# Paddings, masks and row copies in the opening of a two-layer transformer kernel

### What is the reference?

```python
x = x + L0_attn(layernorm(x), gamma, beta, w_qkv)      # causal, 16 heads of 16
x = x + L0_ffn(layernorm(x), w_gate, w_up, w_down)     # 256 -> 704 -> 256, silu, fp4 blocks of 16
x = x + L1_attn(layernorm(x), Wq, bq, ..., Wo, bo)     # causal band of 64 keys, 16 heads of 16
x = x + L1_ffn(layernorm(x), w_gate, w_up, w_down)     # 256 -> 768 -> 256, int weights / 127
# per core: x is 512 x 256 f32
# attention: softmax(mask(q @ k.T * hd**-0.5)) @ v for each head
# fp4: w / (block max / 6) rounded to {0, .5, 1, 1.5, 2, 3, 4, 6}, times the scale
```

### What was edited?

On GpSimd `masks.2` goes behind the first low part of the transposed weights, `masks.3` to the end of the second half's quantisation, and the ones for the second chunk's keys are written by GpSimd and no more by VectorE. VectorE forms both affine inputs before both low parts of `w0`. ScalarE splits `w0.1` before it pads q. The twelve row copies of stage 0 are no longer all issued by SyncE: the four of the high parts are issued by ScalarE behind its own `qk.0.0` and `qk.0.1`, on semaphores of their own.

```diff
 ORDERS = {
     "PE":
-warm.11@0 tp.0.0@4 warm.5@0 tp.0.1@1 warm.8@0 qk.0.0@0 ...
+warm.10@0 tp.0.0@4 warm.3@0 tp.0.1@1 warm.12@0 qk.0.0@0 ...
     "ACT":
-kpad.1.1 w0.0 qpad.1.0 w0.1 tp.0.0 tp.0.1 qpad.1.1 qk.0.0 kpad.1.0 wq.0.4 v.0 qk.0.1 tpa.1.1 tpa.1.0 tp.1.1 tp.1.0
+kpad.1.1 w0.0 w0.1 tp.0.0 tp.0.1 qpad.1.0 qpad.1.1 qk.0.0 rowsh.0.0 rowsh.0.1 kpad.1.0 wq.0.4 v.0 qk.0.1 rowsh.0.2
+rowsh.0.3 tpa.1.1 tpa.1.0 tp.1.1 tp.1.0
     "DVE":
-kpad.0.1 kpad.0.0 st.0.0 ag.0.0 ln.0.0.0 st.0.1 ag.0.1 ln.0.1.0 ln.0.0.1 w0.0 ln.0.1.1 tp.0.0 tp.0.1 w0.1 tp.0.1
-tp.0.0 st.1.1 ...
+kpad.0.0 st.0.0 ag.0.0 ln.0.0.0 st.0.1 ag.0.1 ln.0.1.0 ln.0.0.1 ln.0.1.1 tp.0.0 tp.0.1 w0.0 w0.1 tp.0.0
+tp.0.1 st.1.1 ...
     "Pool":
-masks.0 qpad.0.0 masks.1 ln.0.0.0 ln.0.1.0 masks.2 qpad.0.1 ln.1.1.0 wq.0.3 ln.1.0.0 masks.3 wq.0.7 tp.1.0 tp.1.1
-wq.1.3 wt.0.0 wq.1.7 wt.0.1 ...
-... hq.2.3.7 ln.3.0.0 bo.2
+masks.0 qpad.0.0 masks.1 ln.0.0.0 ln.0.1.0 kpad.0.1 qpad.0.1 ln.1.1.0 wq.0.3 ln.1.0.0 wq.0.7 tp.1.0 tp.1.1
+wq.1.3 wt.0.0 masks.2 wq.1.7 wt.0.1 ...
+... hq.2.3.7 masks.3 ln.3.0.0 bo.2
     "SP":
-xload.0 wload.0 xload.1 wload.1 rows.0.0 rows.0.1 rows.0.0 rows.0.1 rows.0.2 rows.0.2 rows.0.3 rows.0.3 negmax.0.0
+xload.0 wload.0 xload.1 wload.1 rows.0.0 rows.0.1 rows.0.2 rows.0.3 negmax.0.0
...
-                    for n in (1, 2) if step in begun else (0,):
+                    for n in (1, 2) if step in begun or i == 0 else (0,):
...
+                elif kind == "kpad":
+                    pool.memset(k_rows[step[2]][:, :, 0:HS].bitcast(F32), 1.0).then_inc(sems["k_padded_later"], 1)
...
                         pe.wait_ge(*at(f"rows_in{g}", ("rows", i, g)))
+                        if i == 0:
+                            pe.wait_ge(*at(f"rows_high{g}", ("rowsh", 0, g)))
...
+                elif kind == "rowsh":
+                    g = step[2]
+                    c = g // 2
+                    act.wait_ge(*at(k_padding(0, c), ("kpad", 0, c)))
+                    act.wait_ge(*at("q_padded0", ("qpad", 0, c)))
+                    act.wait_ge(*at("qk_hi", ("qk", 0, c)))
+                    dst = rows[c][0:KX:KX // HD, heads_of(g), :, 0:HS].rearrange("d h w n -> d (h w) n")
+                    src = qk[c][g % 2 * GH * HD:(g % 2 + 1) * GH * HD, 0:3:2, :]
+                    act.dma_start(dst.bitcast(F32), src.bitcast(F32)).then_inc(sems[f"rows_high{g}"], 16)
```

More of the change, by code:

```diff
@@ L131 @@
     "PE": """
-warm.11@0 tp.0.0@4 warm.5@0 tp.0.1@1 warm.8@0 qk.0.0@0 v.0@4 qk.0.1@2 warm.3@3 tp.1.1@7 tp.1.0@4 warm.5@3 max.0.0.0@1
+warm.10@0 tp.0.0@4 warm.3@0 tp.0.1@1 warm.12@0 qk.0.0@0 v.0@4 qk.0.1@2 warm.3@3 tp.1.1@7 tp.1.0@4 warm.5@3 max.0.0.0@1
 max.0.0.1@5 max.0.1.0@2 max.0.1.1@0 wt.0.0@3 wt.0.1@7 negmax.0.0@6 max.0.2.0@5 max.0.2.1@2 negmax.0.1@4 qk.1.0@1
@@ new lines @@
+rowsh.0.3 tpa.1.1 tpa.1.0 tp.1.1 tp.1.0 wt.0.0 wt.0.1 wload.2 negmax.0.0 wth.0.0 negmax.0.1 wq.1.4 qk.1.0 negmax.0.2
+wth.0.1 qk.1.1 exp.0.0.0 exp.0.0.1 wt.1.0 exp.0.1.0 wth.1.0 wq.2.4 pv.0.0.1 wt.1.1 wload.3 exp.0.2.0 exp.0.1.1 wth.1.1
+bload.0 pv.0.1.1 negmax.0.3 exp.0.2.1 wt.2.0 negmax.1.0 bload.1 wload.4 wth.2.0 wq.3.4 pv.0.2.1 wt.2.1 exp.0.3.0
+wth.2.1 exp.0.3.1 bsplit.0 bsplit.1 v.1 pv.0.3.1 wt.3.0 wth.3.0 negmax.1.1 exp.1.0.0 exp.1.0.2 exp.1.0.1 wt.3.1
+wload.5 exp.1.0.3 wq.4.4 negmax.1.2 exp.1.1.0 wth.3.1 exp.1.1.1 pv.1.0.3 exp.1.1.2 exp.1.1.3 wt.4.0 xq.1.0.4 exp.1.2.0
@@ new lines @@
+exp.1.2.2 pv.1.1.3 wth.4.0 tpF.1.0 negmax.1.3 wq.5.4 exp.1.2.1 exp.1.2.3 xq.1.1.4 u.1.0 u.1.1 exp.1.3.0 pv.1.2.3
+exp.1.3.1 exp.1.3.2 exp.1.3.3 tpF.1.1 hq.1.0.4 pv.1.3.3 wt.4.1 wth.4.1 hq.1.1.4 wt.5.0 u.1.2 wth.5.0 wt.5.1 u.1.3
+hT.1.0 wth.5.1 xq.2.0.4 hT.1.1 tpF.2.0 hq.1.2.4 hq.1.3.4 xq.2.1.4 u.2.0 hT.1.2 u.2.1 hT.1.3 tpF.2.1 biases.0 hq.2.0.4
+u.2.2 tp.2.0 tp.2.1 hq.2.1.4 u.2.3 qk.2.0 hT.2.0 qk.2.1 hT.2.1 hq.2.2.4 hq.2.3.4 hT.2.2 hT.2.3 negmax.2.0 negmax.2.1
+exp.2.0.0 exp.2.0.1 tp.3.0 tp.3.1 exp.2.1.0 negmax.2.2 qk.3.0 exp.2.1.1 negmax.2.3 qk.3.1 pv.2.0.1 exp.2.2.0 pv.2.1.1
@@ L173 @@
+exp.2.2.1 exp.2.3.0 pv.2.2.1 negmax.3.0 exp.2.3.1 pv.2.3.1 negmax.3.1 exp.3.0.0 tpO.2.0 tpO.2.1 exp.3.0.1 negmax.3.2
+pv.3.0.3 exp.3.1.0 negmax.3.3 exp.3.1.1 tpF.3.0 pv.3.1.3 exp.3.2.0 exp.3.2.1 exp.3.3.0 exp.3.3.1 tpF.3.1 pv.3.2.3
+pv.3.3.3 c.3.0 tpO.3.0 c.3.1 tpO.3.1 h1.3.0 c.3.2 h1.3.1 c.3.3 c.3.4 h1.3.2 tpF.4.0 tpF.4.1 h1.3.3 c.3.5 h1.3.4 c.4.0
+c.4.1 h1.3.5 h1.4.0 c.4.2 h1.4.1 c.4.3 h1.4.2 c.4.4 h1.4.3 c.4.5 h1.4.4 h1.4.5
 """,
     "DVE": """
-kpad.0.1 kpad.0.0 st.0.0 ag.0.0 ln.0.0.0 st.0.1 ag.0.1 ln.0.1.0 ln.0.0.1 w0.0 ln.0.1.1 tp.0.0 tp.0.1 w0.1 tp.0.1
@@ L176 @@
-tp.0.0 st.1.1 wq.0.0 ag.1.1 st.1.0 wq.0.1 ln.1.1.0 ag.1.0 wq.0.2 qk.0.0 vpad.0 ln.1.0.0 wq.1.0 ln.1.1.1 ln.1.0.1
+kpad.0.0 st.0.0 ag.0.0 ln.0.0.0 st.0.1 ag.0.1 ln.0.1.0 ln.0.0.1 ln.0.1.1 tp.0.0 tp.0.1 w0.0 w0.1 tp.0.0
+tp.0.1 st.1.1 wq.0.0 ag.1.1 st.1.0 wq.0.1 ln.1.1.0 ag.1.0 wq.0.2 qk.0.0 vpad.0 ln.1.0.0 wq.1.0 ln.1.1.1 ln.1.0.1
 wq.1.1 wq.0.5 qk.0.1 wq.1.2 wq.0.6 max.0.0.0 max.0.0.1 max.0.1.0 max.0.1.1 max.0.2.0 max.0.2.1 wq.1.5 qk.1.0 wq.1.6
@@ L199 @@
     "Pool": """
-masks.0 qpad.0.0 masks.1 ln.0.0.0 ln.0.1.0 masks.2 qpad.0.1 ln.1.1.0 wq.0.3 ln.1.0.0 masks.3 wq.0.7 tp.1.0 tp.1.1
-wq.1.3 wt.0.0 wq.1.7 wt.0.1 wq.2.3 wt.1.0 wq.2.7 wt.1.1 wq.3.3 out.0.0 out.0.1 wt.2.0 wt.2.1 wq.3.7 bsplit.0 out.0.2
+masks.0 qpad.0.0 masks.1 ln.0.0.0 ln.0.1.0 kpad.0.1 qpad.0.1 ln.1.1.0 wq.0.3 ln.1.0.0 wq.0.7 tp.1.0 tp.1.1
+wq.1.3 wt.0.0 masks.2 wq.1.7 wt.0.1 wq.2.3 wt.1.0 wq.2.7 wt.1.1 wq.3.3 out.0.0 out.0.1 wt.2.0 wt.2.1 wq.3.7 bsplit.0 out.0.2
 wt.3.0 out.0.3 wq.4.3 bsplit.1 lnF.1.0.0 lnF.1.1.0 wq.4.7 xq.1.0.3 wt.3.1 xq.1.0.7 wq.5.3 wt.4.0 xq.1.1.3 ints.0
@@ L204 @@
 xq.2.0.3 u.1.3 lnF.2.1.0 wt.5.0 xq.2.0.7 hq.1.2.3 hq.1.3.3 xq.2.1.3 hq.1.2.7 wt.5.1 hq.1.3.7 xq.2.1.7 u.2.0 u.2.1
-hq.2.0.3 ln.2.0.0 ln.2.1.0 hq.2.1.3 u.2.2 hq.2.0.7 u.2.3 hq.2.1.7 hq.2.2.3 hq.2.3.3 hq.2.2.7 hq.2.3.7 ln.3.0.0 bo.2
+hq.2.0.3 ln.2.0.0 ln.2.1.0 hq.2.1.3 u.2.2 hq.2.0.7 u.2.3 hq.2.1.7 hq.2.2.3 hq.2.3.3 hq.2.2.7 hq.2.3.7 masks.3 ln.3.0.0 bo.2
 ln.3.1.0 ints.1 bo.3 lnF.3.0.0 lnF.3.1.0 lnF.4.0.0 lnF.4.1.0
@@ L286, in whole_silu, with k_padding @@
     return (step[1], step[2]) >= (2, 0)
+def k_padding(i, c):
+    return "k_padded_later" if (i, c) == (0, 1) else f"k_padded{i % 2}"
 def increments(step):
@@ L316, in increments @@
         "tpa": {"x_shifted": 1},
-        "rows": {f"rows_in{step[2] if kind == 'rows' else 0}": 48},
+        "rows": {f"rows_in{step[2] if kind == 'rows' else 0}": 32 if i == 0 else 48},
+        "rowsh": {f"rows_high{step[2] if kind == 'rowsh' else 0}": 16},
         "tp": {"xT_ps": 1, "xT_hi": 1, split_of(min(i, 3)): 1, **({"xT_aff": 1} if i == 0 else {})},
@@ L344, in increments @@
         "vpad": {"v_padded": 1},
-        "kpad": {f"k_padded{i % 2}": 1},
+        "kpad": {k_padding(i, step[2] if kind == "kpad" else 0): 1},
         "qpad": {f"q_padded{i % 2}": 1},
@@ L355 @@
     "ACT": ["nm_round", "w0_hi", "xT_hi", "qk_hi", "v_ready", "exps", "oT_ready", "oT_hi", "xTF_hi", "tanh_ready", "hT_hi", "h1_hi",
-            "wt_raw", "wt_hi", "wq_unit", "qx_unit", "qh_unit", "x_shifted", "b_hi", "k_padded1", "q_padded1", "w_loaded0", "w_loaded1", "b_loaded0", "b_loaded1", "biases_in"],
+            "wt_raw", "wt_hi", "wq_unit", "qx_unit", "qh_unit", "x_shifted", "b_hi", "k_padded1", "q_padded1", "rows_high0", "rows_high1", "rows_high2", "rows_high3", "w_loaded0", "w_loaded1", "b_loaded0", "b_loaded1", "biases_in"],
     "DVE": ["v_biased", "g_ready", "h1_ready", "stats", "mean", "moments", "statsF", "meanF", "momentsF", "sums_in", "w_zeroed", "xh_ready", "xhF_ready", "xT_ready", "qk_ready", "max_done",
@@ L359 @@
             "qh3", "xTF_ready", "act_ready", "hT_ready", "x_ffn", "wq_max", "wq_floor", "wq1", "wq_sum", "wq3", "w0_lo", "k_padded0", "xT_aff", "xT_first", "v_padded"],
-    "Pool": ["q_padded0", "wt_lo", "h_ready", "rstd", "rstdF", "xT_split", "x_att", "xb_ready", "qx2", "xq_ready", "qh2", "hq_ready", "wq2",
+    "Pool": ["k_padded_later", "q_padded0", "wt_lo", "h_ready", "rstd", "rstdF", "xT_split", "x_att", "xb_ready", "qx2", "xq_ready", "qh2", "hq_ready", "wq2",
              "wq_ready", "b_lo", "masks_ready", "ints_in0",
@@ L625, in _ @@
                     else:
-                        sp.wait_ge(*at(f"k_padded{i}", ("kpad", i, c)))
+                        sp.wait_ge(*at(k_padding(i, c), ("kpad", i, c)))
                         sp.wait_ge(*at(f"q_padded{i}", ("qpad", i, c)))
-                    for n in (1, 2) if step in begun else (0,):
+                    for n in (1, 2) if step in begun or i == 0 else (0,):
                         of_q, of_k = PASSES[n]
@@ L1082, in _ @@
                         act.wait_ge(*at(f"rows_in{g}", ("rows", i - 1, g)))
+                        if i == 1:
+                            act.wait_ge(*at(f"rows_high{g}", ("rowsh", 0, g)))
                     if a == 0:
```

### What did one profiled run look like?

How to read it: one execution, slowest core, us unless ns; L and a number is a source line. 1 busy time by engine, 2 the same in 40 slices (tenths; PEclk the granted TensorE clock), 3 DMA queues, 4 the chain that set the end, 5 groups by cost and what they waited for, 6 DMA issues and landing times.

```text
span 180.3 us, 4241 instructions; the slowest of 8 cores (178.4 to 180.3 us)
## 1 busy us (share of the span) xinstructions
PE 167.3 (93%) x1477; PEld 140.7 (78%) x1477; DVE 144.4 (80%) x326; ACT 110.8 (61%) x213; POOL 95.5 (53%) x136
## 2 busy tenths in 40 slices
PE   5878797999999999999799899999998999999992
PEld 1356686767876679786499799999897989898992
DVE  6998989798999978669999899996374674289782
ACT  5867644877888687977364553265633546654860
POOL 6679794657699757989997965063000011002000
PEclk9999999999999999999999999999999999999999
DMA  6813544574602000900001006607552000000011
GB/s 143 254 68 102 153 122 144 138 157 141 221 1 80 5 0 12 340 1 4 0 4 59 0 4 167 182 2 175 133 151 75 3 5 1 5 0 0 4 58 58
DMA packets 11860, 14.30 MB, mean 79 GB/s; under 512 B 1280, under 2 KB 10688, under 8 KB 11840
## 3 DMA queue, kind: packets, MB, share of 16 engines
q1 hardware_dynamic: 8960, 8.20, 16.4%
q10 hardware_dynamic: 1824, 3.48, 7.1%
q0 software_dynamic: 1056, 2.36, 4.4%
HBM read 7.15 MB, written 0.52 MB: 43 GB/s over the span
## 4 chain that ended last, share of the span: by engine, by line
PE 67%; DVE 10%; POOL 9%; DMA 5%; issue 4%; SPq 2%; ACT 1%; DVEq 0%; POOLq 0%; ACTq 0%
PE ps L923 8%; PE ps L1015 6%; PE ps L889 6%; PE ps L970 6%; DMA rows<-qk 5%; PE ps L850 5%; PE ps L898 4%; PE ps L858 3%; PE ps L853 3%; PE ps L894 3%; PE ps L1028 3%; PE ps L817 2%; POOL ln_rs L710 2%; PE ps L903 2%; PE ps L981 2%
## 5 line engine op out<-in xcount | busy, mean ns | idle before, releaser
L1335 DVE TENSOR_REDUCE negm<-ps 128x4 f32<-128x768 f32 (+4 forms) x40 | 39.5, 1001 | 6.6 <-PE ps L858 3.5
L1108 ACT ACTIVATE work<-ps 128x1024 f32<-128x1024 f32 (+3 forms) x40 | 32.3, 832 | 10.8 <-PE ps L898 6.8
L710 POOL TENSOR_TENSOR ln_rs<-ln_ve,neg_half 128x1 f32<-128x1 f32 x16 | 10.0, 625 | 45.9 <-DVE ln_ve L1221 45.6
L597 POOL TENSOR_TENSOR work<-work,q_neg 128x768 f32<-128x768 f32 (+4 forms) x18 | 17.8, 992 | 12.6 <-DVE work L594 11.5
L1038 ACT ACTIVATE work<-ps 128x256 f32<-128x256 f32 (+3 forms) x34 | 14.4, 435 | 10.2 <-PE ps L923 5.7
L587 POOL TENSOR_TENSOR work<-work,q_maxima 128x768 f32<-128x768 f32 (+4 forms) x18 | 17.8, 991 | 0.0
L850 PE MATMUL ps<-rows 127*128 127x128 f32 (+3 forms) x64 | 16.1, 362 | 1.7 <-DMA rows<-qk 1.7
L923 PE MATMUL ps<-work 128*32 128x256 f32 (+3 forms) x352 | 17.0, 321 | 0.0
L889 PE MATMUL ps<-rows 128*128 128x256 f32 (+1 forms) x96 | 15.9, 292 | 0.0
L781 PE MATMUL ps<-identb 128*128 128x512 bf16 x47 | 13.2, 431 | 2.2 <-POOLq L665 2.2
L591 DVE SCALAR_TENSOR_TENSOR work<-work 128x768 f32<-128x768 f32 (+4 forms) x18 | 13.1, 730 | 2.3 <-ACT work L1172 1.1
(11 more groups left out here) (153 smaller groups left out, 488.4 us busy)
## 6 DMA issues: line engine op xcount, KB each, us to landing
rows<-qk SPq DMA_DIRECT2D x48, 128.0 KB, 2.6
w_first<-in_w_gu POOLq DMA_DIRECT2D x1, 1536.0 KB, 8.2
work<-in_w_att ACTq DMA_DIRECT2D x2, 512.0 KB, 5.1
work<-in_w_qkv ACTq DMA_DIRECT2D x2, 384.0 KB, 5.3
work<-in_w_gu SPq DMA_DIRECT2D x2, 384.0 KB, 5.0
w_gu_h<-in_w_dn POOLq DMA_DIRECT2D x1, 768.0 KB, 6.1
work<-in_w_dn ACTq DMA_DIRECT2D x2, 352.0 KB, 4.5
work<-in_x SPq DMA_DIRECT2D x2, 256.0 KB, 4.1
```

What stands on the lines that cost most here:

```text
L597: return eng.tensor_tensor(blocks(dst), blocks(xn), per_block(q_neg[w], xn.shape[-1] // BLK), ALU.mult)
L710: pool.tensor_tensor(ln_rs[w][:, t:t + 1], ln_ve[w][:, t:t + 1], neg_half[:, :], ALU.pow)\
L1108: act.activation(dst, head_columns(s, n, heads)[:, :, skip:n], ACT.Exp, scale=HD ** -0.5)\
L1335: dve.tensor_reduce(dst, src, AX_X, ALU.max, negate=True).then_inc(sems["max_done"], 1)
```

### How long did it take before?

| | before |
|---|---|
| median of 3 runs | 182.48 us |
| the profiled execution | 182.12 us, span of the slowest core 180.3 us |
| TensorE busy | 167.3 us (93%) |
| VectorE busy | 144.4 us (80%) |
| ScalarE busy | 110.8 us (61%) |
| GpSimd busy | 95.5 us (53%) |
| chain that ended last | PE 67%, DVE 10%, POOL 9%, DMA 5% |
| row copies | 48 issues by SyncE's queue, 128 KB each, 2.6 us to landing |

### Faster or slower?

The kernel now needs 2.8% more time.

The changed kernel takes 187.23 us (187.01 to 187.59) beside 182.13 us for the kernel before in the same comparison: 5.10 us more, a ratio of 1.0283 with a 95% interval of 1.0247 to 1.0319. The forecast was 181.8 us, within 180.2 to 183.1.

What follows compares the result with a forecast made beforehand. TensorE, running in order, was held by row copies not landed and by GpSimd. 1.2 to 2 us gained by 29 us, 0.9 to 1.6 given back at the weight transpose, about 0.7 left: 182.5 less 0.7, 181.8 us, range 180.2 to 183.1.

Steps and rivals of the forecast that it cites:

- VectorE loses one row memset: VectorE's opening, first 35 us: one row memset fewer, the rest the same work in another order, counted as 0.3 us.
- The fourth group's rows should then be in time: Fourth head group's score matmuls: the 1.19 us stop behind a row copy goes, TensorE 1.2 to 2 us ahead at 29.
- ScalarE's issues: Four copy issues added on ScalarE: first two, about 1.2 us, beside 0.89 us idle; last two push the next transposed input.
- strongest way to the other side: ScalarE's issues take a microsecond each, not 0.6, delaying the second high part and its copies: 183.5 us; no own chance.
- The late band_q mask: masks.2, some 4.6 us, ahead of GpSimd's weight scaling: done at 32.8, 0.9 to 1.6 us given back at the weight transpose.
- The late band_k mask: masks.3 on GpSimd, moved to where that engine is idle: costs nothing.

### Why was the prediction wrong?

**The main cause.** The change cost 5.10 us (187.23 beside 182.13), and two pieces of GpSimd's new order make it. First, the two `rows` memsets of GpSimd came to stand back to back exactly while VectorE runs the second normalisation, a one-input operation from SBUF to SBUF. It was held until both were done, 3.52 us in place of 0.41. TensorE stood still for up to 2.6 us at a transpose of the first input, its clock fell in or just behind the stop on five of eight cores (a granted 0.50 to 0.67 from 10 to 15 us), and on the slowest core the first score matmuls began at 22.7 us, not 19.6. With that one operation written in a form of two inputs, at the same moment beside the same memsets, it took 0.48 us and the kernel's excess fell from 5.10 to 2.85 us, with the clock full in that stretch. Second, the band_q mask, 4.6 us of GpSimd's time, stood ahead of the scaling of weights that TensorE transposes next. TensorE stood still 1.9 to 2.0 us there, and its clock then fell on half the cores, to a granted 0.65, 0.50, 0.50 and 0.64 in the four microseconds from 37 on the slowest. With the normalisation rewritten and the mask moved as well, to where GpSimd had idled behind the row memsets, the kernel took 181.76 us beside 181.75. That move was worth 2.84 us (184.6 less 181.76, the 184.6 a median of only four executions).

**"VectorE loses one row memset, but the rest of its opening is the same work in another order, and I count 0.3 us there."** This is the step that failed worst: the opening of VectorE was counted as 0.3 us shorter, and one operation in it grew by 3.1 us. The step counted work and not what would run beside it. In the kernel before, the band mask (the end of its memset of 0.57 us and its first selects) ran beside the second normalisation, which took 0.41 to 0.44 us on all cores; the row memsets that moved up in its place held it. The Trainium skill, SBUF — State Buffer, section Who interferes with whom, states that VectorE's tensor_scalar can run in a two-port mode that takes a port pair shared with GpSimd, that whichever comes second is blocked and not slowed, and that an operation of VectorE with two SBUF inputs does not contend with one of GpSimd that only writes. The trace and the runs agree: 3.52 us for the one form and 0.48 for the other, beside the same memsets. The hold did not end with the first memset, though: on seven of eight cores it took in the second, which began 1.75 us later.

**The copies: "The fourth group's rows should then be in time, so TensorE is 1.2 to 2 us ahead at 29 us."** That the copies would be waited for less was right: 1.7 us became 0.3. That it would be worth 1.2 us or more was not. The number was read on the slowest core alone. A copy there landed after 5.93 us and held the fourth group to 28.84 us; on the other seven cores that group began at 27.5 to 27.9 us, and where they waited for copies at all (five of them, 0.5 to 1.0 us), it was at the second group. With the normalisation free and the band mask out of the way, the fourth group began at 26.9 to 27.5 us: 0.3 to 0.7 us ahead on these seven cores and 1.8 on the slowest. The time of that kernel, 181.76 beside 181.75 us, shows no gain from it. With only four of the twelve copies handed to ScalarE in the kernel before, the time was 182.15 us beside 181.75, a ratio of 1.0031 (0.9998 to 1.0064).

**ScalarE's issues.** They were counted as 1.2 us for the first two, falling into 0.89 us of idle time and so nearly free. They kept ScalarE from computing for 1.47 us, and the 0.6 us beyond the gap passed on: the second high part began 0.57 us later, a transpose of TensorE waited 1.2 us in place of 0.6, and with the handed-over copies alone the first score matmuls began at 20.2 us on most cores beside 19.6. The fear named as the strongest way to the other side, a microsecond for each issue and 183.5 us, did not come about: an issue took 0.6 to 0.75 us, and ScalarE's issues were in the kernel that took 181.76 us.

**The late band_q mask: "0.9 to 1.6 us are given back there."** The mechanism was right, the size was not. With the opening freed of the hold, the scaling ended at 33.0 to 33.6 us (forecast 32.8), TensorE waited 1.9 to 2.0 us for it, and the transpose came 1.1 to 1.8 us later than in the kernel before on seven cores (33.2 to 33.7 us, beside 31.9 to 32.2) and no later on the slowest. What the sum had no term for is what comes behind a stop: the five cores whose clock fell ended at 181.4 to 182.3 us, the three that kept it at 180.1 to 181.0, and the slowest core is the metric. With the mask in the gap as well, the cores ended at 178.3 to 179.5 us. Between these two executions, by the medians of the cores, the stop is worth about 1.8 us and the fall of the clock 1.4 us more. In all the late mask cost 2.84 us (184.6 beside 181.76), not 0.9 to 1.6.

**The late band_k mask** was counted as free, in idle time of GpSimd (5.6 us from 113 us on in the kernel before). That it costs nothing agrees with the kernel that holds it there and takes 181.76 us; it wasn't tried alone.

**The range and the chances.** A chance of 0.08 was given to over 1% slower. The sum took gains and costs from one core's chain and had no term for operations that meet in time, nor for the clock; both misses lie on the same side. The sum doesn't close by itself either: a scaling done at 32.8 us, for a transpose run at 33.23 before, leaves about 0.4 us whichever gain ahead of it is taken, and 0.7 comes out only with the 0.3 us of VectorE counted once more on top.

### What carries over to other kernels?

When work of GpSimd is moved, look at what VectorE runs in its new place: a one-input operation from SBUF to SBUF can be held for the whole of a long memset, and for two in a row (3.5 us here), and the profile books that as busy time, so compare the longest duration of a line with its median. A two-input form of the same arithmetic (0.48 us), or the mask in place of the memsets (0.41 us), avoided it here. Read a wait that a change is to remove on all the cores before it goes into a sum, and count a stop of TensorE with what its clock may lose behind it.

### What did the runs show of the hardware that was not expected?

- The hold can span two operations of GpSimd in a row or end after the first: 3.50 to 3.53 us on seven cores and 1.76 on one in the changed kernel, and 1.75 to 1.76 on all eight with the band_q mask in the gap, though nothing ahead of the memsets differed on VectorE's or GpSimd's list. Where VectorE came in between, the second memset grew from 1.80 to 1.95 us. What decides between the two stays open.
- The hold did not reach every tensor_scalar: with the band_q mask in the gap, four of them that read PSUM began at 8.6 to 9.6 us, beside the second memset, and took 0.39 to 0.41 us, as the 0.40 to 0.41 us in the kernel before.
- The second normalisation of the kernel before began at 8.28 us, while GpSimd's memset of the band mask (128x576 bf16, 7.86 to 8.43 us) was still running, and took 0.41 us. So not every overlap with a memset showed a hold.
- A stop of 1.9 to 2.0 us of TensorE at the weight transpose was followed by a fall of the clock on some cores and not on others of the same execution: four of eight in the changed kernel, five of eight with only the normalisation rewritten. In the opening of the changed kernel a stop of 1.9 to 2.6 us came with a fall on five of seven cores.
